# An attention and mixture-of-experts kernel: the causal mask written into PSUM by ScalarE instead of added by a TensorE matmul

### Which function is being tuned?

```python
q = _apply_rope(q, angles)
k = _apply_rope(k, angles)
...
allowed = (j <= i) & (j > i - (WINDOW + 1))
scale = 1.0 / jnp.sqrt(jnp.float32(hd))
scores = jnp.einsum('bqhd,bkhd->bhqk', q, k) * scale
scores = jnp.where(allowed[None, None], scores, jnp.float32(-jnp.inf))
probs = jax.nn.softmax(scores, axis=-1)
out = jnp.einsum('bhqk,bkhd->bqhd', probs, v).reshape(B, S, N_HEADS * hd)
```

### What does the change do?

ScalarE writes the mask, in float32, into a score's bank as soon as the bank is released (`mask(b, s)`), and the score's matmuls are added onto that; the wait for the bank and for the mask's load moves from TensorE to ScalarE, and TensorE waits for the mask instead (`mask_in`). The four transposes in a bank are issued so that only the first has `start`. The bank of the first row's transposes and the banks of the idle matmuls at the beginning are renamed to fit. The order of TensorE's remaining work is the same.

```diff
@@ -100,7 +100,7 @@
         pj, work, wo_bank, post = bank[0:2], bank[2:6], bank[6], bank[7]
         acc, gt_bank, ht_bank, gu_bank, y_bank = bank[0:4], bank[4], bank[5], bank[6], bank[7]
         end_bank = bank[4:7]
-        h0_bank = [post, work[0]]
+        h0_bank = [post, pj[1]]
 
 
         SLOT = 2 * PER * DC * INTER + PER * D + HALF * D
@@ -169,9 +169,6 @@
         mod_s = sb("mod_s", [P, 4 * D])
         mask_s = sb("mask_s", [P, 3, P])
         ident = mask_s[:, 2]
-
-        mask_b = mask_s[:].rearrange("p m k -> p (m k)").bitcast(BF16).rearrange("p (m k w) -> p m k w", m=3, w=2)
-        ident_b = mask_b[:, 2, :, 1]
         gate_s = sb("gate_s", [P, DC, EXPERTS])
         swg_s = sb("swg_s", [P, DC, SHARED])
         swu_s = sb("swu_s", [P, DC, SHARED])
@@ -233,6 +230,7 @@
         h0_ready, h0_hi = sem("h0_ready"), sem("h0_hi")
         in_c, in_x0, in_x, in_mod_t, in_mod, in_ident = (sem("in_c"), sem("in_x0"), sem("in_x"), sem("in_mod_t"),
                                                          sem("in_mod"), sem("in_ident"))
+        mask_in = sem("mask_in")
         in_rope, in_mask, in_tail = sem("in_rope"), sem("in_mask"), sem("in_tail")
         in_chunk = [sem(f"in_chunk{k}") for k in range(CHUNKS)]
         w_hi_ready, w_lo_pool, w_lo_dve, h_hi_ready = (sem("w_hi_ready"), sem("w_lo_pool"), sem("w_lo_dve"),
@@ -555,6 +553,20 @@
                 act.wait_ge(pj_full, PJ_USES * b + PJ_V[t] + 1)
                 nc.scalar.activation(v_s[:, 0, t, :], pj[PJ_V[t] % 2][:], ACT.Copy).then_inc(v_hi, 1)
 
+            def mask(b, s):
+
+                n = WORK_SCORE[s]
+                need(act, *work_release(b, n - 4))
+                dst = work[n % 4][:]
+                if s % 3 == 0:
+                    ins = nc.scalar.activation(dst.rearrange("p (h k) -> p h k", h=GROUP),
+                                               mask_s[:, 1].unsqueeze(1).to_broadcast([P, GROUP, P]), ACT.Copy)
+                else:
+                    ins = nc.scalar.activation(dst.rearrange("p (h k) -> p h k", h=2),
+                                               mask_s[:, 0:2].rearrange("p m k -> p (m k)").unsqueeze(1)
+                                               .to_broadcast([P, 2, 2 * P]), ACT.Copy)
+                ins.then_inc(mask_in, 1)
+
             def exps(b, s):
 
                 g, i = divmod(s, 3)
@@ -598,15 +610,23 @@
                 swap(b, 0)
                 swap(b, 1)
                 swap(b, 2)
+                if not tail:
+                    act.wait_ge(in_mask, 32)
+                mask(b, 0)
                 swap(b, 3)
+                mask(b, 1)
                 values(b, 0)
+                mask(b, 2)
                 values(b, 1)
+                mask(b, 3)
                 if not tail:
                     split_high(4)
                 swap(b, 4)
                 exps(b, 0)
+                mask(b, 4)
                 swap(b, 5)
                 exps(b, 1)
+                mask(b, 5)
                 exps(b, 2)
                 swap(b, 6)
                 if not tail:
@@ -621,11 +641,14 @@
                     split_high(6)
                 exps(b, 4)
                 exps(b, 5)
+                mask(b, 6)
                 if tail and shared:
                     shared_tanh(b - 1, 1)
                 swap(b, 8)
                 take_probs(b, 0)
+                mask(b, 7)
                 swap(b, 9)
+                mask(b, 8)
                 exps(b, 6)
                 exps(b, 7)
                 take_mix(b, 0)
@@ -634,8 +657,11 @@
                 if not tail:
                     split_high(7)
                 exps(b, 8)
+                mask(b, 9)
                 take_probs(b, 1)
+                mask(b, 10)
                 exps(b, 9)
+                mask(b, 11)
                 exps(b, 10)
                 take_mix(b, 1)
                 if not tail:
@@ -1246,7 +1272,7 @@
             def idle_clock(n):
 
                 for i in range(n):
-                    mm(work[1 + i % 3][:], zero_s[:, 0:P], zero_s[:], start=True, stop=True)
+                    mm(work[i % 4][:], zero_s[:, 0:P], zero_s[:], start=True, stop=True)
 
             pe.wait_ge(zero_ready, 1)
             idle_clock(12)
@@ -1309,17 +1335,13 @@
 
                 g, i = divmod(s, 3)
                 pe.wait_ge(*roped(b, 2 * g + 3))
-                need(pe, *work_release(b, WORK_SCORE[s] - 4))
+                pe.wait_ge(mask_in, 12 * b + s + 1)
                 dst = work[WORK_SCORE[s] % 4]
                 if i == 0:
-                    mm(dst[:].rearrange("p (h k) -> p h k", h=GROUP), ident_b,
-                       mask_b[:, 1, :, 1].unsqueeze(1).to_broadcast([P, GROUP, P]), start=True, stop=True)
                     for h in range(GROUP):
                         last = mm(dst[:, h * P:(h + 1) * P], q_s[:, g % 2, h, 0:P], k_s[:, g, 0:P],
                                   start=False, stop=True, skip_group_check=True)
                 else:
-                    mm(dst[:].rearrange("p (h m k) -> p h m k", h=2, m=2), ident_b,
-                       mask_b[:, 0:2, :, 1].unsqueeze(1).to_broadcast([P, 2, 2, P]), start=True, stop=True)
                     for n in range(2):
                         last = mm(dst[:, n * SEQ:(n + 1) * SEQ], q_s[:, g % 2, 2 * (i - 1) + n, P:SEQ], k_s[:, g, :],
                                   start=False, stop=True, skip_group_check=True)
@@ -1337,7 +1359,9 @@
                     for h in range(GROUP):
                         src = (prob_near[:, g % 2, h, :] if i == 0
                                else prob_far[:, g % 2, h, (i - 1) * P:i * P])
-                        last = nc.tensor.transpose(work[n % 4][:, h * P:(h + 1) * P], src, ident)
+
+                        last = mm(work[n % 4][:, h * P:(h + 1) * P], src, ident, start=(h == 0), stop=True,
+                                  is_transpose=True, skip_group_check=True)
                     last.then_inc(tr_full, 1)
 
             def mix(b, g):
@@ -1444,8 +1468,6 @@
                 project_v(b, 0)
                 project_v(b, 1)
                 project(b, 4)
-                if not tail:
-                    pe.wait_ge(in_mask, 32)
                 score(b, 0)
                 project(b, 5)
                 score(b, 1)
```

### What does the profiler show before the change?

The page is one execution under the profiler, slowest core; times in us unless marked ns, Lnnn a source line. Parts: engine busy times, 40 slices in busy tenths (PEclk is TensorE's granted clock), DMA queues, the critical chain, the costliest instruction groups (busy, mean ns, idle before and its releaser), DMA issues.

```text
span 395.4 us, 7665 instructions
## 1 busy us (share of the span) xinstructions
PE 363.1 (92%) x2645; PEld 294.5 (74%) x2647; DVE 277.6 (70%) x581; ACT 194.9 (49%) x562; POOL 160.2 (41%) x138
## 2 busy tenths in 40 slices
PE   8789889898999999989999999799998799999994
PEld 4767677787887989888798998688876366666663
DVE  4799788968987676798667679867578553343344
ACT  3557867433767644376764437766311233333330
POOL 2338772513667241476724157753100732220003
PEclk9899999999999999999999999999999999999999
DMA  7990001000000001000000100197788499999943
GB/s 253 385 345 7 2 0 56 0 2 0 3 34 0 2 2 54 0 0 33 0 0 0 53 2 2 46 383 269 264 283 297 129 394 373 358 353 351 356 148 106
DMA packets 20771, 52.83 MB, mean 134 GB/s; under 512 B 2853, under 2 KB 9733, under 8 KB 20745
## 3 DMA queue, kind: packets, MB, share of 16 engines
q1 hardware_dynamic: 19288, 49.22, 35.6%
q0 software_dynamic: 768, 2.62, 2.1%
q10 hardware_dynamic: 688, 0.66, 0.5%
HBM read 50.11 MB, written 2.38 MB: 133 GB/s over the span
## 4 chain that ended last, share of the span: by engine, by line
PE 53%; DVE 24%; issue 10%; ACT 5%; DMA 3%; POOL 3%; SPq 1%; DVEq 1%; POOLq 0%; ACTq 0%
PE bank L1366 9%; PE bank L1563 7%; PE bank L1294 7%; PE bank L1351 6%; PE bank L1604 5%; PE bank L1324 4%; DVE nmax L825 3%; ACT area L568 3%; DMA slots<-in_wq 2%; PE bank L1340 2%; PE bank L1618 2%; DVE area L812 2%; PE bank L1614 2%; DVE mixing L847 2%; PE bank L1385 2%
## 5 line engine op out<-in xcount | busy, mean ns | idle before, releaser
L456 POOL TENSOR_TENSOR rotation<-rotation 128x512 f32<-128x512 f32 x40 | 55.2, 1384 | 66.9 <-ACT rotation L545 66.6
L1294 PE MATMUL bank<-h_cur,weights 128*128 128x256 f32 x456 | 64.1, 294 | 5.1 <-DVE mixing L841 2.2
L568 ACT ACTIVATE area<-bank,nmax 128x128 f32<-128x128 f32 (+1 forms) x128 | 52.2, 421 | 32.4 <-DVE nmax L825 32.3
L1294 PEld LDWEIGHTS bank<-h_cur,weights 128*128 128x128 f32 x456 | 58.4, 195 | 10.4 <-DVE mixing L841 4.0
L468 POOL TENSOR_TENSOR area<-area,rinv 128x512 f32<-128x512 f32 x32 | 37.1, 1180 | 44.0 <-DVE rinv L831 44.0
L1366 PE MATMUL bank<-weights,split_s 128*128 128x256 f32 x384 | 50.3, 286 | 1.5 <-DVE split_s L853 1.3
L1366 PEld LDWEIGHTS bank<-weights,split_s 128*128 128x128 f32 x384 | 47.4, 191 | 3.5 <-issue 2.8
L544 ACT ACTIVATE rotation<-bank 64x512 f32<-64x512 f32 x40 | 23.8, 594 | 38.6 <-DVE area L812 38.2
L1351 PE MATMUL bank<-mixing 128*128 128x512 f32 x144 | 37.4, 404 | 0.3 <-DVE mixing L847 0.3
L825 DVE TENSOR_REDUCE nmax<-bank 128x2 f32<-128x512 f32 (+1 forms) x48 | 31.9, 678 | 6.6 <-PE bank L1324 6.6
L847 DVE TENSOR_TENSOR mixing<-bank,mixing 128x512 fp32r<-128x512 f32 x48 | 30.1, 682 | 6.8 <-ACT mixing L577 6.6
(11 more groups left out here) (156 smaller groups left out, 637.0 us busy)
## 6 DMA issues: line engine op xcount, KB each, us to landing
slots<-in_w_gate SPq DMA_DIRECT2D x11, 704.0 KB, 8.2
slots<-in_w_up SPq DMA_DIRECT2D x11, 704.0 KB, 10.7
slots<-in_w_down_a SPq DMA_DIRECT2D x11, 512.0 KB, 12.6
slots<-in_w_down_b SPq DMA_DIRECT2D x22, 96.0 KB, 13.4
rotation<-in_w_gate SPq DMA_DIRECT2D x3, 704.0 KB, 11.6
rotation<-in_w_up SPq DMA_DIRECT2D x3, 704.0 KB, 14.1
slots<-in_wq SPq DMA_DIRECT2D x4, 512.0 KB, 10.2
slots<-in_wo SPq DMA_DIRECT2D x4, 512.0 KB, 10.4
```

The costliest lines, as they stand in the source:

```text
L456: nc.gpsimd.tensor_tensor(swap_s[:, r % 2], swap_s[:, r % 2], sin.unsqueeze(1).to_broadcast([P, 2, SEQ]), ALU.mult).then_inc(sin_done, 1)
L568: last = nc.scalar.activation(dst[:, g % 2, h, :], scores[:, n * w:(n + 1) * w], ACT.Exp, bias=nmax[:, g % 2, col:col + 1], accum_out=psum ...
L1294: last = mm(dst[:, i * SEQ:(i + 1) * SEQ], by_feature(k)[:, u, c, h * HD:(h + 1) * HD], h_cur[:, v, c, :], start=(c == u == v == 0), stop= ...
```

### How fast was the old version?

| what | before |
|---|---|
| time, median of three runs | 396.6 us |
| time of the profiled execution, and its span | 397.43 us, 395.4 us |
| TensorE matmul busy | 363.1 us (92%) |
| VectorE busy | 277.6 us (70%) |
| ScalarE busy | 194.9 us (49%) |
| GpSimd busy | 160.2 us (41%) |
| granted TensorE clock, mean | 0.995 of full speed |
| from 140 to 197 us (57 us): TensorE, VectorE, ScalarE busy | 54.4, 43.2, 31.5 us |

### What was expected?

In the attention rows VectorE (with short links on ScalarE) and then mostly TensorE were taken to set the pace in turn. The sum was 396.6 - 4.6 + 6.0 = 398.0 us, range 392.0 to 402.5.

### Did it help?

New time over old: 1.0148, so slower.

The changed kernel takes 403.91 us (median of 4 runs, 401.65 to 405.24) against 397.0 us for the kernel before (median of 4). The ratio is 1.0148, with a 95% interval of 1.0113 to 1.0183, so about 5.9 us. The profiled execution has a span of 401.1 us, against 395.4 us.

What follows compares the result with a forecast made beforehand.

Steps and rivals of the forecast that it cites:

- a gain of 4.6 us on TensorE: Attention, scores 7 to 11, where TensorE carries the chain: five mask matmuls of 0.23 us saved a row, four rows.
- a loss of 6.0 us for writes that stand in ScalarE's order ahead of the chain of waits: Attention, masks 5, 6 and 7: up to 0.6 us each, taken as 1.5 us a row, in four rows.
- Mask 10: Attention, after mix 1: with mask 11 it may also delay the copies; no size given.
- idle time of ScalarE nearby: Around masks 5, 6 and 7: absorbs some of their 1.8 us a row, leaving 1.5 us.
- The transposes' flag: Transposes in a bank: changes no count of columns, given nothing.

### Why was the prediction wrong?

The prediction was 398.0 us (392.0 to 402.5): a gain of 4.6 us on TensorE, for five scores a row at 0.23 us, against a loss of 6.0 us for writes that stand in ScalarE's order ahead of the chain of waits. Measured were 403.91 us.

**The main cause was named.** The change is slower because four of ScalarE's twelve mask writes in a row stand in front of work that others wait for. ScalarE works in program order: mask 5 stands before the exponentials of score 2 and mask 6 before a tanh of the shared expert. Masks 7 and 10 stand between the release of a bank by VectorE's subtraction and the score that needs the bank. With these four put back on TensorE the kernel took 398.41 us, a ratio of 1.0002 to the kernel before; with these four alone on ScalarE it took 404.38 us (1.0166). That each write costs the same is refuted by the same two runs. The Trainium skill, page "PSUM — Partial Sum Buffer", section "Engine vs sequencer instructions", says that ScalarE's queue is strictly first in, first out; the trace agrees, with a reciprocal and a tanh's consumer on VectorE waiting 0.67 and 0.66 us longer behind a 0.60 us write.

The step that failed shows when each row is cut at the start of score 7's matmuls, for the kernel before, the changed one, and one that leaves the masks out of the computation, so that neither engine pays for them (us up to that point / from there to the next row's first projection; the first row is counted from the start of the execution, the last one to the shared expert's first matmul behind it; one profiled execution each):

| row | before | changed | without masks |
|---|---|---|---|
| first | 50.49 / 32.32 | 48.57 / 32.46 | 48.52 / 32.54 |
| second | 39.40 / 30.97 | 40.98 / 31.03 | 39.20 / 30.39 |
| third | 38.07 / 30.99 | 39.81 / 32.70 | 37.82 / 30.46 |
| last | 34.74 / 30.45 | 36.81 / 30.89 | 35.79 / 30.01 |

**The step that failed: the gain on TensorE's part of the chain, with nothing set against it.** From score 7's matmuls on the prediction had four masks less, 4 x 0.23 = 0.92 us a row or 3.7 us in all, and no cost. The changed kernel gained nothing there: it is 0.14, 0.06, 1.71 and 0.44 us longer than before, 2.35 us together, so about 6 us off. Three things made it so.

- Even the kernel without masks is only 0.58 and 0.53 us shorter there in the two middle rows. The output projection of group 0 waits for VectorE's split: it starts 1.03 us behind the matmuls of score 8 (194.25 - 193.22), where it was 0.67 us before (196.80 - 196.13), so 0.36 of the 0.92 us became a longer wait. The chain of waits had put this stretch on TensorE. The kernel without masks takes 394.32 us beside 397.55 us, a ratio of 0.9915 or 3.4 us, instead of the 4.6 us of the prediction; in its profiled execution, too, the clock was at 0.50 for a while in the last row, from 250 to 253 us.
- Mask 10 was named as a possible delay and left out of the sum. Score 10 waits 0.39 us for it: from the start of score 9's matmuls to the start of its own it is 1.45 us (205.75 - 204.30), where it was 1.12 us with a mask matmul between them (202.51 - 201.39). The matmuls right behind such waits also take longer: score 10 holds TensorE for 0.78 us (206.53 - 205.75) instead of 0.67 us (203.18 - 202.51).
- The clock was not in the sum at all. TensorE's granted clock fell to 0.50 behind two of its longer waits in the profiled execution, with `mix` at 3.41 us instead of 2.42. With matmuls on zeros in these waits it stayed up there and the third row took 70.88 us instead of 72.51. That is most of the 1.71 us in the table. How much the clock is in the median stays open: with the matmuls on zeros the kernel took 402.67 us (ratio 1.0112, its interval overlaps that of 1.0148), the span of its profiled execution was no shorter (401.2 us, with the clock down at another place in the experts), and in the second row of the changed kernel a wait of 2.40 us had no fall behind it.

**Up to score 7 the cost came out about right, in part by luck.** The prediction took up to 0.6 us for each of masks 5, 6 and 7, 1.8 us a row, lowered it to 1.5 us for idle time of ScalarE nearby, and charged it in four rows. In the two middle rows nothing was absorbed. The changed kernel reaches score 7 there 1.78 and 1.99 us later than the one without masks, and in the third row this is made of about 0.65 us for each of the three. ScalarE's idle time lay ahead of the exponentials, where it waited for VectorE's maxima; from there to the delayed link it worked without a pause. Against the kernel before, the second, third and last row came out 1.58, 1.74 and 2.07 us longer up to score 7, where 1.5 - 0.23 = 1.27 us was in the sum. The first row made up for that: it has no work of a finished row, and there the removal won 1.92 us, of which 0.4 us arose ahead of the first score. Together it is 3.5 us, where the sum had 5.1. The last row lost although the tanh behind mask 6 is run in the middle rows only. In it TensorE waits 2.99 us instead of 1.68 us for exponentials ahead of the second bank of transposes; which writes cause that is not shown.

In the medians the two terms are these: the changed kernel lies 2.33% or about 9.3 us above the kernel without masks, where the sum had a cost of 6.0; and that kernel lies 3.4 us below the kernel before, where the sum had a gain of 4.6.

**The transposes' flag** was given nothing, and the rows agree: twelve transposes take 1.47 us in both kernels.

### What carries over to other kernels?

An engine's free share says whether work fits, not what it delays: for work moved into an in-order queue, list the next instruction behind each place and ask who waits for that one. If the place is behind a wait and ahead of a link of the chain, count the full duration (0.67 and 0.66 us came through for writes of 0.60 us). A buffer released late by a third engine is a poor place to insert another hop: from the release of score 7's bank to its matmuls it was 0.4 us with the mask matmul between them and 0.8 us with ScalarE's write. TensorE's wait there grew from 0.85 to 2.41 us, because the delay by mask 6 (0.66 us) arrives there too, and TensorE no longer has a mask matmul of 0.23 us to do ahead of score 6. Where a stretch looks as if one engine carried it, look how close the next engine's results come in before counting a gain there. The value of freeing an engine is cheaply bounded by a kernel that leaves the work out; here it came out at 0.85%, less than a few late writes cost.

### What did the runs show of the hardware that was not expected?

- A ScalarE write of 128x512 float32 from SBUF into a bank takes 0.60 us, the same as a copy of that size out of a bank (0.603 us).
- The granted clock fell to 0.50 for about 3.4 us behind a wait of 2.41 us in one row, and stayed at 1.00 behind a wait of 2.40 us in the row before. A fall that lies ahead of another wait can be nearly free: it cost 0.25 us in the last row and 1.6 us in the third.
- The float32 matmuls of a 128x256 score are listed with 1.10 to 1.13 us where they start right behind a wait at full clock, against 1.02 us behind other matmuls, and the next instruction starts 0.75 to 0.78 us behind their start instead of 0.67 us, so such a wait costs TensorE some 0.1 us beyond its length.
